# Moving the second accumulating DMA, all state sums, a bias addition and a logarithm's buffer within a software-pipelined selective-scan kernel

### What does this kernel compute?

```python
delta = softplus(einsum('btr,dr->btd', dt, dt_proj_w) + dt_proj_b)
dA = exp(delta[..., None] * A)
dBx = delta[..., None] * Bmat[:, :, None, :] * xc[..., None]
def step(h, inp):
    dA_t, dBx_t, C_t = inp
    h = h * dA_t + dBx_t
    y = einsum('bdn,bn->bd', h, C_t)      # sum over the 16 states n
    return (h, y)
y = ys + xc * D_param
y = y * silu(z)
```

### Which lines change?

- The second accumulating DMA (and the first) is issued at the head of slots 8 and 12, ahead of that slot's product, instead of behind it.
- VectorE adds the pairs of states 8 to 11 in slot 0 of the next round, with all other sums, instead of at the end of slot 15.
- The logarithm and the first operation on it are kept in PSUM bank 0 (where the product `bc` was) instead of in `lnd` in SBUF, whenever a unit is being scanned. The logarithm then waits for `resid_done`. Product `h3` of the feed-forward net moves to bank 1, and the two ScalarE copies of `resid` move from slot 10 to slot 9.
- GpSimd adds the bias `b2` in slot 0, ahead of its product with silu(z), instead of in slot 11 (except for the first unit).

```diff
-        BANK = dict(t1=0, conv=0, bc=0, delta=0, z=0, h3=0, t3=1, ...)
+        BANK = dict(t1=0, conv=0, bc=0, delta=0, z=0, h3=1, t3=1, ...)
+        def ln_place(st, b):
+            return wide(slot_in(st, pG[BANK["bc"]], lnd), b)
...
-                     ("bc", (7,), FRONT, 0, resid_done, 1, 1), ("h0", (7,), MIDDLE, 1, hid_done, HF, 1),
+                     ("bc", (7,), FRONT, 0, glim_done, 1, 1), ("h0", (7,), MIDDLE, 1, hid_done, HF, 1),
...
-                     ("h3", (10,), MIDDLE, 0, hid_done, HF, 4), ...
+                     ("h3", (10,), MIDDLE, 1, hid_done, HF, 4), ...
...
+                        if read is glim_done and stages(r)[SCAN] is None:
+                            read = resid_done
...
-                        nc.scalar.activation(wide(lnd, front), wide(expd, front), ACT.Ln, bias=1.0).then_inc(lnd_done, 1)
+                        if st[SCAN] is not None:
+                            act.wait_ge(resid_done, front + 1)
+                        nc.scalar.activation(ln_place(st, front), wide(expd, front), ACT.Ln, bias=1.0).then_inc(lnd_done, 1)
...
-                    if front is not None and n == 10:
+                    if front is not None and n == 9:
                         act.wait_ge(resid_done, front + 1)
...
                     if n == 0 and middle is not None:
+                        sum_pairs(middle, 2)
                         sum_quad(middle, 2)
                         sum_total(middle, 2)
                         sum_pairs(middle, 3)
...
-                        nc.vector.scalar_tensor_tensor(out=wide(lnd, front), in0=of(delta, front), scalar=-1.0, in1=wide(lnd, front),
+                        g = ln_place(st, front)
+                        nc.vector.scalar_tensor_tensor(out=g, in0=of(delta, front), scalar=-1.0, in1=g,
                                                        op0=ALU.add, op1=ALU.subtract).then_inc(g_done, 1)
...
-                        nc.vector.scalar_tensor_tensor(out=wide(lnd, front), in0=wide(lnd, front), scalar=0.0, in1=of(u, front),
+                        nc.vector.scalar_tensor_tensor(out=wide(lnd, front), in0=g, scalar=0.0, in1=of(u, front),
...
-                    if scan is not None and n == SUM_AT:
-                        sum_pairs(scan, 2)
...
                 for n in range(NS):
+                    if scan is not None and n in (8, 12):
+                        k = n // 4 - 2
+                        pool.wait_ge(hC_done, scan * NS + n)
+                        if k == 1:
+                            pool.wait_ge(quad_added[0], 16 * (scan + 1))
+                        nc.gpsimd.dma_start(hC[:, n - 4:n, ...], hC[:, n - 8:n - 4, ...], accum_op=ALU.add).then_inc(quad_added[k], 16)
                     if scan is not None:
                         pool.wait_ge(scan_done, scan * NS + n + 1)
...
-                        if n in (8, 12):
-                            (the same DMA, here behind the product of state n)
...
-                    if n == 11 and front is not None:
+                    if n == (11 if front == 0 else 0) and front is not None:
                         (the addition of b2all, now ahead of the product of ysum with zs)
```

More of the change, by code:

```diff
@@ L294, in mamba_moe @@
         FFN_AT = (12, 12, 13, 13)
-        BANK = dict(t1=0, conv=0, bc=0, delta=0, z=0, h3=0, t3=1, router=1, out=1, t2=1, h0=1, h1=1, h2=1, ffn=1)
+        BANK = dict(t1=0, conv=0, bc=0, delta=0, z=0, h3=1, t3=1, router=1, out=1, t2=1, h0=1, h1=1, h2=1, ffn=1)
         def z_bank(st):
             return slot_in(st, BANK["z"], 1 - BANK["z"])
+        def ln_place(st, b):
+            return wide(slot_in(st, pG[BANK["bc"]], lnd), b)
         def experts_at(slots, n, st):
@@ L315, in _ @@
                      ("z", (5,), FRONT, 0, zs_done, 1, 1), ("t2", (6,), MIDDLE, 1, x2T_done, 1, 1),
-                     ("bc", (7,), FRONT, 0, resid_done, 1, 1), ("h0", (7,), MIDDLE, 1, hid_done, HF, 1),
+                     ("bc", (7,), FRONT, 0, glim_done, 1, 1), ("h0", (7,), MIDDLE, 1, hid_done, HF, 1),
                      ("h1", (8,), MIDDLE, 1, hid_done, HF, 2), ("h2", (9,), MIDDLE, 1, hid_done, HF, 3),
-                     ("h3", (10,), MIDDLE, 0, hid_done, HF, 4), ("ffn", FFN_AT, MIDDLE, 1, res_done, 1, 1),
+                     ("h3", (10,), MIDDLE, 1, hid_done, HF, 4), ("ffn", FFN_AT, MIDDLE, 1, res_done, 1, 1),
                      ("t1", (12,), NORMS, 0, xnfull_done, 1, 1), ("conv", CONV_AT, NORMS, 0, xc_done, 1, 1)]
@@ L687, in drive @@
                 nc.vector.tensor_tensor(wide(B_bank(b, n), b), of(u, b), wide(B_bank(b, n), b), ALU.mult).then_inc(dBx_done, 1)
-            SUM_AT = 15
             def sum_pairs(b, q):
@@ L901, in body @@
                 for n in range(NS):
+                    if scan is not None and n in (8, 12):
[3 more added lines that the diff above has]
+                            pool.wait_ge(quad_added[0], 16 * (scan + 1))
+                        nc.gpsimd.dma_start(hC[:, n - 4:n, 0:length(scan)], hC[:, n - 8:n - 4, 0:length(scan)],
+                                            accum_op=ALU.add).then_inc(quad_added[k], 16)
                     if scan is not None:
@@ L932, in body @@
                                                 ALU.add).then_inc(xb_done, 1)
+                    if n == 0 and middle is not None:
+                        pool.wait_ge(ysum_done, 2 * middle + 2)
+                        nc.gpsimd.tensor_tensor(wide(ysum, middle), wide(ysum, middle), of(zs, middle), ALU.mult).then_inc(yg_done, 1)
+                    if n == 4 and middle is not None:
+                        pool.wait_ge(xb_done, middle + 1)
+                        nc.gpsimd.tensor_tensor(xu(middle), xu(middle), wide(x1, middle), ALU.add).then_inc(xx_done, 1)
                     if n == 3 and middle is not None:
```

### Where does the old version spend its time?

The page is one execution under the profiler, slowest core; times in us unless marked ns, Lnnn a source line. Parts: engine busy times, 40 slices in busy tenths (PEclk is TensorE's granted clock), DMA queues, the critical chain, the costliest instruction groups (busy, mean ns, idle before and its releaser), DMA issues.

```text
span 541.8 us, 7914 instructions
## 1 busy us (share of the span) xinstructions
PE 428.4 (79%) x2465; PEld 336.3 (62%) x2465; DVE 422.3 (78%) x745; ACT 413.1 (76%) x788; POOL 408.7 (75%) x445
## 2 busy tenths in 40 slices
PE   1827462657589969997999799959897998998986
PEld 0513141235367857686768675847596787887876
DVE  2067978996999799879987999979989887855320
ACT  4399774568299959996999689878976978875663
POOL 3264993797498968997899788968897887776333
PEclk9957566688599989999999999999999999999999
DMA  7551086036404550366036603462354035140000
GB/s 215 205 240 74 16 209 243 2 77 195 194 3 98 146 224 2 76 160 239 15 69 167 233 21 79 134 205 73 70 127 137 2 79 144 51 77 4 21 11 11
DMA packets 20410, 58.89 MB, mean 109 GB/s; under 512 B 2032, under 2 KB 13344, under 8 KB 14736
## 3 DMA queue, kind: packets, MB, share of 16 engines
q1 hardware_dynamic: 16240, 41.60, 21.5%
q0 software_dynamic: 4128, 16.78, 15.6%
HBM read 39.24 MB, written 2.36 MB: 77 GB/s over the span
## 4 chain that ended last, share of the span: by engine, by line
POOL 55%; issue 19%; PE 9%; DVE 7%; DMA 5%; ACT 4%; SPq 1%; POOLq 0%; DVEq 0%; ACTq 0%
POOL hC L908 25%; POOL xs L896 11%; POOL rstd L886 4%; DMA hC<-hC 4%; PE pG L382 3%; PE pO L442 3%; POOL hC L916 3%; DVE hs L792 2%; POOL reld L945 2%; POOL delta L949 2%; POOL xs L923 2%; POOL vare L883 1%; POOL ysum L920 1%; PE pH L432 1%; POOL shift L888 1%
## 5 line engine op out<-in xcount | busy, mean ns | idle before, releaser
L908 POOL TENSOR_TENSOR hC<-hs,hC 128x512 f32<-128x512 f32 (+1 forms) x144 | 177.1, 1259 | 40.5 <-DVE hs L792 40.3
L792 DVE TENSOR_TENSOR_SCAN hs<-dA,pBC 128x512 f32<-128x512 f32 (+1 forms) x128 | 146.1, 1141 | 0.2
L442 PEld LDWEIGHTS pO<-m2w,hm 128*128 128x128 f32 x1024 | 122.3, 192 | 13.9 <-issue 12.8
L442 PE MATMUL pO<-m2w,hm 128*128 128x128 f32 x1024 | 127.2, 276 | 3.0 <-ACT ym L521 2.7
L432 PE MATMUL pH<-x3T,m1wp 128*128 128x512 f32 (+1 forms) x432 | 114.7, 402 | 8.6 <-ACT hm L536 8.5
L896 POOL TENSOR_TENSOR xs<-xs,ym 128x512 f32<-128x512 f32 (+1 forms) x72 | 88.6, 1230 | 30.2 <-ACT ym L521 22.9
L536 ACT ACTIVATE hm<-pH 128x512 f32<-128x512 f32 (+1 forms) x144 | 72.5, 546 | 39.7 <-PE pH L432 38.6
L414 PE MATMUL pBC<-bc,sel 96*128 96x512 bf16 (+1 forms) x144 | 57.4, 400 | 56.3 <-DVE hs L792 56.1
L687 DVE TENSOR_TENSOR pBC<-u,pBC 128x512 f32<-128x512 f32 (+1 forms) x144 | 89.8, 623 | 10.8 <-PE pBC L414 10.2
L432 PEld LDWEIGHTS pH<-x3T,m1wp 128*128 128x128 f32 x432 | 75.8, 195 | 28.8 <-ACT hm L536 11.1
L501 ACT ACTIVATE dA<-delta,negA 128x512 f32<-128x512 f32 (+1 forms) x144 | 84.4, 665 | 0.2
(11 more groups left out here) (101 smaller groups left out, 666.9 us busy)
## 6 DMA issues: line engine op xcount, KB each, us to landing
hC<-crows SPq DMA_DIRECT2D x28, 1024.0 KB, 4.5
hC<-hC POOLq DMA_DIRECT2D x14, 1024.0 KB, 7.0
hC<-crows SPq DMA_DIRECT2D x8, 512.0 KB, 4.0
hC<-hC POOLq DMA_DIRECT2D x4, 512.0 KB, 5.1
out<-xs SPq DMA_DIRECT2D x7, 256.0 KB, 5.4
hid<-in_moe_w SPq DMA_DIRECT2D x1, 1024.0 KB, 6.0
m2w<-in_moe_w SPq DMA_DIRECT2D x1, 1024.0 KB, 8.0
ym<-in_conv_rows SPq DMA_DIRECT2D x1, 512.0 KB
```

The lines of the kernel that those rows point to most:

```text
L442: last = nc.tensor.matmul(tok(pO, j), hm[:, (e % 2) * FE + f, j * P:(j + 1) * P], m2w[:, e, f, :], start=(f == 0), stop=(f == FE - 1))
L792: nc.vector.tensor_tensor_scan(hs[:, n % R_H, 0:length(scan)], dA[:, n, 0:length(scan)], wide(B_bank(scan, n), scan), carry[:, n:n + 1] if ...
L908: nc.gpsimd.tensor_tensor(hC[:, n, 0:length(scan)], hs[:, n % R_H, 0:length(scan)], hC[:, n, 0:length(scan)], ALU.mult).then_inc(hC_done, 1)
```

### What were the times without the change?

| what | value |
|---|---|
| median of 3 runs | 541.65 us (541.43 to 542.08) |
| the profiled execution's own time | 543.6 us |
| its span | 541.8 us |
| mean granted TensorE clock | 0.915 |
| busy: PE / DVE / ACT / POOL | 428.4 / 422.3 / 413.1 / 408.7 us |
| share of the chain that ended last: POOL / issue / PE / DVE / DMA / ACT | 55% / 19% / 9% / 7% / 5% / 4% |

### What was expected?

Mid-span, a ring of waits through GpSimd and VectorE, passing the second adding DMA, was taken as the bound. Gains of 10 us (DMA wait), 2 (logarithm) and 1 (bias) gave 541.65 - 13 = 528.7 us, range 518 to 539.5.

### What happened to the run time?

New time over old: 0.9844, so faster.

The changed kernel takes 532.66 us (median of 4 runs, 532.34 to 534.24), against 541.54 us for the kernel before in the same comparison: 8.9 us less, a ratio of 0.9844 with a 95% interval of 0.9824 to 0.9863. The forecast was 528.7 us, a gain of 2.4%; measured is 1.6%. Its profiled execution took 532.42 us, with a span of 530.5 us against 541.8 and a mean granted TensorE clock of 0.931 against 0.915.

What follows compares the result with a forecast made beforehand.

Steps and rivals of the forecast that it cites:

- the wait it named: VectorE, at the pair sum in slot 15, waits for the second adding DMA: 25.6 us over the span, 7 times.
- the DMA term: Early DMAs and later pair sum: about 20 of 25.6 us wait leave VectorE's program, 10 us kept after some is given back.
- The logarithm's term: Two VectorE operations on lnd, moved to PSUM: 1 us saved per round over 7 full rounds, a third on the path: 2 us.
- The bias addition: Adding b2, 1.26 us, leaves GpSimd's busy stretch for its 2.61 us idle gap before ysum; 1 us gained in all.
- The early issue: Second adding DMA issued ahead of GpSimd's product: saves at least the product's 1.22 us of about 3.6 us wait per turn.
- The other side: Slot 0 gets 1.4 us more VectorE and 1.26 us more GpSimd work, h3 queues behind h2: 545 us; slower given 0.10.

### Why was the prediction right, and which terms were off?

The forecast was 528.7 us, within 518 to 539.5, by a gain of 13 us; measured were 532.66 us, a gain of 8.9 us with a ratio of 0.9844 (0.9824 to 0.9863). The direction, the range and the wait it named were right. The chances were less so: a gain of 1.6% is below the 2% from which these comparisons call a kernel faster, so the outcome is "the same", to which the forecast gave 0.07.

**Main cause.** VectorE no longer waits for the second adding DMA ahead of the pair sum, and this wait was on the path in the first two scan rounds, where it was 5.25 and 3.85 us and no expert products run. Keeping the new places of the DMAs and the sum for the first two units alone gave 533.57 us; putting them back for those units too gave 539.86 us. So 6.3 us of the gain hang on two rounds; what is left of the change without them brings 1.9 us. With the sum in its new place and only the DMAs put back the kernel took 536.25 us, so each of the two moves brings about half of what they bring together. The forecast named this wait, and that part was right.

**The size of the DMA term.** The forecast counted 10 us kept out of 25.6 us of wait, spread over seven turns at 3.6 us each. Putting the DMAs and the sum back in the changed kernel cost 7.2 us (539.86 - 532.66). The forecast argued from one turn of the chain in the middle of the span, 7.19 us of DMA, and took it for all seven. Followed through the whole kernel before, the chain passes through this DMA in the first two rounds (7.49 and 8.34 us) and in that one of the five later rounds alone, which the forecast happened to read. The five later waits, 16.5 us, disappeared, and the five rounds between the second and the seventh unit's product with silu(z) went from 274.2 to 273.1 us. So it was partly luck that the term came near: 10 us were to come from a share of seven equal waits, and some 7 came, nearly all from two. VectorE's idle time in the five later rounds went from waiting for the DMA to waiting for TensorE. These are the groups of waits of VectorE in that stretch, first before, then after (us in total, times, longest):

```profile
DVE hC L696 <- DMA hC<-hC: 16.5, 5, 3.9
DVE bc L829 <- ACT mid L642: 2.3, 2, 1.2
DVE ym L767 <- PE pO L442: 1.8, 4, 0.7
```

```profile
DVE pBC L695 <- PE pBC L420: 18.1, 20, 1.7
DVE ym L773 <- PE pO L448: 8.2, 7, 1.7
```

What sets the pace of those rounds stays open. Their engines are busy 230 to 243 of 273 us. With a third of the matmuls of the experts' hidden product left out the changed kernel took 534.59 us, though at a lower granted clock (0.94 against 0.98 in that stretch); with GpSimd adding only half of the columns of the experts' outputs, 43 us less work for it, it took 535.0 us. Neither engine's amount of work alone was seen to set it; a ring of waits through all four engines would fit, but was only argued. VectorE was not lightened by itself.

**The logarithm's term was taken as a small one that adds up, and it is neither.** The forecast gave 2 us for its two VectorE operations, independent of the DMAs. With the logarithm left in SBUF, the early DMAs and the late sum on the kernel before gave only 539.22 us (ratio 0.9951), and the two operations grew from 31.4 to 40.1 us in all: one ran 4.57 us beside the DMA's issue and three unbroken operations of GpSimd. With the logarithm in PSUM and its companions (`h3` in the other bank, the two copies a slot earlier), and the bias addition left in its old place, the kernel took 531.71 us (ratio 0.9802). So that group is worth some 7.5 us beside the early DMAs (by the ratios 0.0149 of the time), while with DMAs and sum in their old places it and the bias move together bring 1.9 us. Which of the companions matters was not tried.

**The bias addition.** Forecast: 1 us gained in a gap of GpSimd. With it put back the kernel took 531.71 us against 532.66: no gain. In slot 0 it runs beside VectorE's sums, whose last addition then took 1.15 us on average in place of 0.63, and the bias addition itself took 1.60 us in place of 1.20. With the bias put back that last addition took 0.69 us again in each full unit, where beside the bias it had taken up to 1.65 us.

**The early issue.** The forecast gave it at least the product's 1.22 us in each round. With only the DMAs put back the changed kernel took 536.25 us: 3.6 us by the medians, 0.0046 by the ratios. The DMA waits that come back, 3.16 and 1.80 us, stand in the first two rounds and nowhere else.

**The other side.** The feared loss, slot 0 too full and `h3` behind `h2`, is not seen in the sum: the rounds with experts did not grow. The sum moved to slot 0 alone, on the kernel before, gave 533.07 us (ratio 0.9842, 0.9792 to 0.9891), as much as the whole change by a different way: 4.35 us up to the second unit's product with silu(z), the rest later. Adding the early DMAs to it took the kernel to 539.22 us. So the three other moves are not needed for the gain: they cost or mend each other, which the forecast's sum of independent terms could not show.

### What carries over to other kernels?

Before a removed wait is multiplied by its number of rounds, look at marks in time: in a pipelined kernel it can be on the path while the pipeline fills, and mostly slack once all stages run. One turn of the chain does not speak for the others: follow it through the whole span and count the turns. Parts of a change on a shared resource do not add up: a VectorE operation with two SBUF inputs beside an unbroken run of GpSimd operations is a hidden cost, which moving GpSimd's work can raise (31.4 to 40.1 us here); putting one input in PSUM took it off. Where four engines are all busy 84 to 89% of the time, the busy share names none of them as the bound: that is shown only when one is made lighter and the time follows. And try the smallest part of a change alone: here one moved call brought the whole gain.

### What was not expected of the hardware?

- A VectorE operation on 128x512 with both inputs in SBUF took 4.57 us beside GpSimd's DMA issue and three operations in a row; with one input in PSUM it took 0.69 us beside the same kind of work. In the five rounds where this happened (4.56 to 4.74 us, once with only 256 columns) it did not get its turn between GpSimd's operations, and ended only after the third.
- With a third of the hidden product's matmuls left out (144 of 2465), TensorE's busy time fell from 428.4 to 414.5 us before and from 426.0 to 411.6 us after. The mean granted clock fell from 0.915 to 0.895 and from 0.931 to 0.907, and the matmuls of the experts' output went from 278 to 290 ns in the changed kernel. Less work gave no more speed at all, 543.01 us against 542.96 for the kernel before.
